# The first pass of a four-layer graph kernel: the column that two groups share, from a one-hot matmul instead of the placed buffer

## The chip, the cores and the metric

One core of a Trainium2 chip runs the whole program. The metric is the device time of one execution in microseconds (us); the kernel before has a median of 3438.66 us in three runs. The engines are TensorE (PE, with its weight loads shown apart as PEld), VectorE (DVE), ScalarE (ACT), GpSimd (POOL) and SyncE (SP, which issues DMAs).

## The reference

A graph of N = 3125 nodes with 128 features and 100,000 edges, sorted by destination, goes through four layers. Cut to what matters:

```python
h = relu(layernorm(x)); x = x + L0(h)   # sum over edges of w * h[src], per destination and one of 8 types; a matrix per type
h = relu(layernorm(x)); x = x + L1(h)   # sum over edges of w * h[src] per destination, divided by the degree; one matrix
h = relu(layernorm(x)); x = x + L2(h)   # two rounds of means per destination and one of 10 types; a matrix per type
h = relu(layernorm(x)); x = x + L3(h)   # mean of h[src] per destination; one matrix; rows normalised
```

L1 needs the same edge weights and the same edges as L0, so the sum of L1 can be a dense product with a matrix A, where A[s, d] is the sum of the weights of the edges from node s to node d.

## The kernel before

Edges are laid out as 784 tiles of 128, one edge per partition; two tiles are a group, so there are 392 groups of 256 edges. Because edges are sorted by destination and a node has some 32 of them, the destinations of a group lie in a window of 14 consecutive nodes (WIN) that begins with the destination of its first edge (`base`). Eight groups are a ring (RING), sixteen are one turn of the loops and finish 128 destination nodes (BODY).

There are four stages: a first pass with gathers (pass 0, which computes L0 and builds A), a dense pass (pass 1, which computes L1 with A), and two more passes with gathers (2 and 3, the two rounds of L2; pass 2 also builds counts for L3). The change acts in pass 0 and in the preparation before it.

In pass 0 each group goes through these steps, written out by hand for each engine and tied by semaphores:

- POOL (`pool_fast`, gather at L530) fetches the source rows of the group's two tiles from memory by indirect DMA, up to eight groups ahead. It waits for the indices, which ACT copies for two groups at a time (`act_stage_pair`, L682) once TensorE has used the slots.
- DVE (`dve_build`, L1299) builds one-hots three groups ahead (LAG): `oh` (type and place in the window, times the weight, 112 wide, L1319) and `a_oh_w` (upper part of the source number and place in the window, times the weight, 25 x 14 = 350 wide, L1337). Before the latter it waits for the adjacency product of four groups earlier.
- ACT (`act_build`, L650) builds `lo_oh_w`, the one-hot of the source number modulo 128, in two steps: distances (L657) and a rectification (L667). Also three groups ahead; there are slots for four groups.
- TensorE (`pe_group`, L928) multiplies gathered rows by `oh` (L938; counts at L945) and `lo_oh_w` by `a_oh_w` (L962). The second product is the group's part of A: 128 x (25 blocks x 14 columns) in PSUM.
- DVE (`dve_add`, L1343) adds the first product to a ring of sums (L1353). ACT (`act_place`, L669) copies the second product into the buffer `abuf` at the group's column (L675).
- After each ring of eight groups SP (`sp_flush_ring`, L399) writes the buffer's 96 columns to the matrix A in memory (L406, 1200 KB); two buffers take turns.

The last destination of a group is often the first of the next, and the next group's placement overwrites that column. So the column has to be carried over. In pass 0 this is a third matmul into the first column of every block (L967), with the identity as weights and the column of the placed buffer as the moving operand. TensorE therefore waits for the preceding group's placement, and needs the column's number in a register: it reads four numbers from `carry_row` at every fourth group (`loads`, L644, called in `pe_gather_pass`). In pass 2 the same column comes from a matmul of the preceding tile's one-hots, with a one-hot of the upper source number (`c_oh`, 25 wide) as the moving operand; its keys `ckey` are -1 where an edge does not share the column.

The waits in question are, in pass 0 (ai = 0, adj_done starts at OHRING = 4):

```python
act.wait_ge(adj_done, g + (ai * NG + 1))            # L660, ahead of the rectification for group g
act.wait_ge(adj_done, g + (OHRING + ai * NG + 1))   # L672, ahead of the placement of group g
pe.wait_ge(placed, g + (ai * NG + 1))               # L956, ahead of the product: bank of two groups ago
pe.wait_ge(placed, g + (ai * NG + BANKS))           # L966, ahead of the carry: the preceding group
```

On ACT the order in one group is: finishing steps of the preceding 128 nodes, `act_build` for group g+3, `act_place` for group g, and after every second group `act_stage_pair` (`act_pass02`, L752). On DVE: finishing steps (at group 1 of a turn the copy of 128 finished nodes out of the ring and its clearing, L606 and L609), `dve_build` for group g+3, `dve_add` for group g; the offsets into the ring are read four at a time (L646) at groups 0, 4, 8 and 12 of a turn. TensorE does the products with the eight type matrices (L999) before group 5 of a turn.

Of the kernel before, what the change touches and what calls it, by code (L numbers as in the profile page):

```python
# [18 lines left out]
I32 = mybir.dt.int32  # L19
# [34 lines left out]
PE_LOADS = {0: 4}  # L54
# [14 lines left out]
def graph_layers(nc, x_in, src_in, dst_in, base_in, type8_in, logit_in, w_in, comp_in, bases_in,  # L69
# [30 lines left out]
    with ctx:  # L100
        def sb(name, shape, dt=F32):
            return ctx.enter_context(nc.sbuf_tensor(name, shape, dt))
# [56 lines left out]
        carry_row = sb("carry_row", [1, NG], I32)  # L159
# [37 lines left out]
        pieces = carve(PIECES * PIECE * CHUNK).rearrange("p (s b n) -> p s b n", s=PIECES, n=CHUNK)  # L197

# [451 lines left out]
        def act_build(act, k, g, u):  # L650

            ai = BUILDS[k]

            act.wait_ge(lo_ready, g + ai * (NG + LAG))
            act.sem_inc(act_go, 1)
            for j in range(GT):
                act.activation(dist[:, j, :], iota[:, 0:P], ACT.Abs,  # L657
                               bias=neglo[:, bass.ds(GT * g + j, 1)]).then_inc(dist_ready, 1)
            act.wait_ge(dist_ready, GT * g + (GT * ai * (NG + LAG) + GT))
            act.wait_ge(adj_done, g + (ai * NG + 1))  # L660
            if k == 0:
                s = (u % OHRING) * GT
                lo = lo_oh_w[:, s:s + GT, :]
            else:
                s = (u % RING) * GT
                lo = lo_oh_c[:, s:s + GT, :]
            act.activation(lo, dist[:, :, :], ACT.Relu, bias=ones, scale=-1.0).then_inc(lo_ready, 1)  # L667
# [260 lines left out]
        def pe_group(pe, k, g, u, ring_no, parity, carry):  # L928
# [34 lines left out]
            if carry is not None and k == 0:  # L963

                before = parity if u % RING else 1 - parity
                pe.wait_ge(placed, g + (ai * NG + BANKS))  # L966
                last = pe.matmul(first, ident[:, :], abuf[:, :, before, bass.ds(carry, 1)],  # L967
                                 start=False, stop=True)
            elif carry is not None:

                s = (u * GT - 1) % (RING * GT)
                last = pe.matmul(first, lo_oh_c[:, s, :], c_oh[:, u // HALF, u % HALF, :].unsqueeze(2),
                                 start=False, stop=True)
# [44 lines left out]
        def pe_gather_pass(pe, k):  # L1018
            def ring_turns(g, ring_no, parity, b=None, first_turn=0):
                carries = [None] * RING  # L1020
                for u in range(RING):
                    if k == 2:
                        carries[u] = 0
                    if k == 0 and u % PE_LOADS[k] == 0:
                        n = PE_LOADS[k]
                        carries[u:u + n] = loads(carry_row, g + u, n, mybir.EngineType.PE, CAP - 1)
# [272 lines left out]
        def dve_build(dve, k, g, slot):  # L1299
# [27 lines left out]
            dve.wait_ge(adj_done, g + (ai * NG + 1))  # L1327
            if ai and slot % HALF == 0:
# [245 lines left out]
        def dve_fast(dve):  # L1574

            link(dve.tensor_copy(place_row[:, :], off_f[0:1, :]))
            link(dve.tensor_copy(carry_row[:, :], place_row[:, :]))
            starts_f = base_f[0:1, 0:NG].rearrange("p (i u) -> p i u", u=RING)[:, :, 0]
            link(dve.tensor_tensor(okb[0:1, 0:ITER - 1], starts_f[:, 1:], starts_f[:, 0:ITER - 1], ALU.subtract))
            link(dve.tensor_copy(carry_row[:, :].rearrange("p (i u) -> p i u", u=RING)[:, 1:, 0],  # L1580
                                 okb[0:1, 0:ITER - 1]))
# [18 lines left out]
            link(dve.tensor_tensor(base_row[:, 0:NG], base_f[0:1, 0:NG], okb[0:1, :], ALU.add))  # L1600
            mark(dve.scalar_tensor_tensor(akey[:, 0:NT], hi_f, float(WIN), local[:, 0:NT], ALU.mult, ALU.add))
# [171 lines left out]
        def _(dve):  # L1773
# [49 lines left out]
            link(dve.scalar_tensor_tensor(okb, off_f, float(CAP - WIN), okb, ALU.is_le, ALU.mult))  # L1823
# [80 lines left out]
```

## Time and profile before

| what | value |
|---|---|
| median of three runs | 3438.66 us (3431.58, 3438.66, 3450.05) |
| the profiled execution | 3445.07 us, its span 3443.2 us |
| busy in the span: PE | 2473.3 us (72%) |
| PEld (weight loads, beside PE) | 1753.7 us (51%) |
| DVE | 2091.9 us (61%) |
| ACT | 1559.1 us (45%) |
| POOL | 2295.7 us (67%) |
| granted clock of TensorE, mean | 0.812 of full speed |
| chain that ended last, largest | POOL L530 28%, DMA of the gathers 18% |

The span runs from the first to the last instruction; the execution's own time is 1.9 us longer. Busy shares are averages over four stages that differ: in the first third of the span, which is pass 0, TensorE is the busiest engine, in the last two thirds POOL is. The chain is followed back from the last instruction, at each step to what released it; a row "issue" in it is time in which the engine waited for nothing that the profile shows.

### The profile page before, as it was taken

The page shows a single profiled execution, that of the slowest core. Times are in us where ns is not written, and L with a number is a line of the kernel's source. Part 1 is how long each engine was busy: PE and PEld are TensorE (multiplying, and loading weights), DVE is VectorE, ACT ScalarE, POOL GpSimd, SP SyncE. Part 2 cuts the span into 40 slices and gives each one's busy share as a digit, 9 for nine tenths or more (in the row PEclk, how much of TensorE's full clock was granted, in tenths as well). Part 3 has the DMA queues.
Part 4 walks back from the last instruction along what each step waited for, and adds up shares of the span by engine and source line. Part 5 has one row for each costly group of instructions (what it writes and reads, how often), then busy time and mean ns, then how long its engine had stood idle before and what let it go on. Part 6 is the DMA issues. An engine that isn't in the chain of part 4 may idle for free.

```text
span 3443.2 us, 69247 instructions
## 1 busy us (share of the span) xinstructions
PE 2473.3 (72%) x11594; PEld 1753.7 (51%) x11641; DVE 2091.9 (61%) x7308; ACT 1559.1 (45%) x4317; POOL 2295.7 (67%) x2379
## 2 busy tenths in 40 slices
PE   0888888898888997766666666665666666666566
PEld 0666666666666644545445444443444444444443
DVE  7766766676666624566666666665355555555556
ACT  1555655565555413666666666662122222222221
POOL 4676776777766402777777777774777777777770
PEclk9999999999999997677766777776577777777775
DMA  3678777777788883222222222211222212212121
GB/s 120 88 107 103 103 105 101 105 106 99 105 127 124 126 294 115 54 54 54 54 54 54 54 55 54 54 53 47 53 53 53 53 53 52 53 52 53 53 53 24
DMA packets 276078, 272.87 MB, mean 79 GB/s; under 512 B 200662, under 2 KB 217568, under 8 KB 275680
## 3 DMA queue, kind: packets, MB, share of 16 engines
q1 hardware_dynamic: 200544, 116.23, 21.0%
q0 software_dynamic: 75264, 154.29, 20.2%
q14 instruction: 254, 2.08, 0.2%
q8 instruction: 16, 0.26, 0.0%
HBM read 203.75 MB, written 66.61 MB: 79 GB/s over the span
## 4 chain that ended last, share of the span: by engine, by line
POOL 28%; issue 22%; PE 21%; DMA 18%; DVE 5%; ACT 2%; DVEq 1%; ACTq 1%; POOLq 0%; SPq 0%; PEldq 0%
POOL work L530 28%; DMA work<-node_table,stage 18%; PE bank L962 6%; PE bank L938 5%; PE bank L1139 4%; PE bank L1003 2%; PE bank L999 1%; DVE agg L1406 1%; ACT stage L682 1%; PE bank L1066 1%; DVE agg L606 1%; DVEq L646 1%; PE bank L967 1%; ACTq L646 0%; PE bank L945 0%
## 5 line engine op out<-in xcount | busy, mean ns | idle before, releaser
L530 POOL DMA_INDIRECT work<-node_table,stage x2352 | 2284.8, 971 | 1066.6 <-issue 831.2
L938 PE MATMUL bank<-work 128*128 128x140 f32 (+1 forms) x4704 | 1171.8, 369 | 759.9 <-DMA work<-node_table,stage 372.2
L938 PEld LDWEIGHTS bank<-work 128*128 128x128 f32 x4704 | 851.6, 239 | 1031.1 <-issue 457.6
L962 PE MATMUL bank<-agg 128*128 128x350 f32 (+1 forms) x2352 | 839.3, 470 | 0.0
L1321 DVE TENSOR_SCALAR work<-iota,key 128x140 f32<-128x140 f32 x1580 | 409.3, 300 | 354.3 <-issue 267.3
L675 ACT ACTIVATE agg<-bank 128x350 f32 x784 | 372.2, 475 | 552.0 <-PE bank L967 323.3
L657 ACT ACTIVATE agg<-iota,agg 128x128 f32<-128x128 f32 x1580 | 540.4, 391 | 169.8 <-issue 129.5
L1353 DVE TENSOR_TENSOR agg<-agg,bank 128x140 f32 (+1 forms) x1176 | 336.1, 286 | 430.9 <-PE bank L938 376.8
L962 PEld LDWEIGHTS bank<-agg 128*128 128x128 f32 (+1 forms) x2352 | 375.5, 173 | 122.6 <-issue 9.5
L667 ACT ACTIVATE agg<-agg,cols 128x256 f32<-128x256 f32 (+1 forms) x790 | 401.6, 508 | 29.5
L682 ACT ACTIVATE stage<-src 128x4 int32 (+1 forms) x588 | 115.4, 196 | 652.8 <-PE bank L938 652.8
L1337 DVE TENSOR_SCALAR agg<-iota,agg,weight 128x350 f32<-128x350 f32 x790 | 342.7, 476 | 86.6 <-PE bank L967 76.1
L1319 DVE TENSOR_SCALAR work<-iota,key,weight 128x112 f32<-128x112 f32 x790 | 239.0, 356 | 194.6 <-issue 183.1
L1340 DVE TENSOR_SCALAR agg<-iota_h,agg 128x350 bf16<-128x350 f16 x790 | 234.3, 338 | 0.0
L1406 DVE SCALAR_TENSOR_TENSOR agg<-bank,inv,agg 128x128 f32<-128x128 f32 (+1 forms) x500 | 175.3, 351 | 75.2 <-DVE agg L1406 11.6
L967 PEld LDWEIGHTS bank<-agg,ident 128*128 128x128 f32 x782 | 147.9, 194 | 103.5 <-issue 34.4
L1003 PE MATMUL bank<-wts,agg 128*128 128x128 f32 (+1 forms) x1000 | 154.3, 323 | 5.1 <-DVE agg L1377 5.1
L1066 PE MATMUL bank<-agg 128*128 128x512 bf16 (+1 forms) x458 | 146.0, 434 | 15.4 <-DVE hb L1451 9.2
L1003 PEld LDWEIGHTS bank<-wts,agg 128*128 128x128 f32 (+1 forms) x1000 | 147.3, 231 | 7.4 <-issue 5.9
L1139 PE MATMUL bank<-agg,hb 128*128 128x512 f32 (+3 forms) x350 | 143.5, 558 | 6.1 <-ACT agg L838 6.1
L967 PE MATMUL bank<-agg,ident 128*128 x782 | 123.6, 246 | 1.9 <-ACT agg L675 0.8
L703 ACT ACTIVATE cols<-f_mv,cols 128x1 f32<-128x1 f32 (+1 forms) x75 | 22.0, 294 | 224.4 <-DVE f_mv L1420 173.0
(167 smaller groups left out, 1499.4 us busy)
## 6 DMA issues: line engine op xcount, KB each, us to landing
adjacency_weights<-agg SPq DMA_DIRECT2D x49, 1200.0 KB
agg<-adjacency_weights SPq DMA_DIRECT2D x30, 1280.0 KB, 6.2
work<-node_table,stage POOLq DMA_INDIRECT x2352
agg<-in_logits SPq DMA_DIRECT2D x1, 3920.0 KB, 15.1
node_table<-work SPq DMA_DIRECT2D x48, 64.0 KB
out<-x SPq DMA_DIRECT2D x6, 256.0 KB
node_table<-hb SPq DMA_DIRECT2D x4, 320.0 KB
agg<-adjacency_weights SPq DMA_DIRECT2D x5, 132.5 KB, 2.5
```

What stands on the lines that cost most here:

```text
L530: return pool.indirect_dma_start(dst, None, table, bass.IndirectOffsetOnAxis(ap=index, axis=0))
L657: act.activation(dist[:, j, :], iota[:, 0:P], ACT.Abs, bias=neglo[:, bass.ds(GT * g + j, 1)]).then_inc(dist_ready, 1)
L667: act.activation(lo, dist[:, :, :], ACT.Relu, bias=ones, scale=-1.0).then_inc(lo_ready, 1)
L675: act.activation(to, bank[2 + u % BANKS][:, 0:NB * WIN].rearrange("p (b n) -> p b n", n=WIN), ACT.Copy).then_inc(placed, 1)
L938: last = pe.matmul(ps[:, 0:n], msg[:, s, :], oh[:, s % (OHRING * GT), 0:n], start=(j == 0), stop=(j == GT - 1))
L962: last = pe.matmul(pa, lo, a, start=(j == 0), stop=(j == GT - 1 and carry is None))
L967: last = pe.matmul(first, ident[:, :], abuf[:, :, before, bass.ds(carry, 1)], start=False, stop=True)
L1003: last = pe.matmul(bank[5 + r // 4][0:m, (r % 4) * F:(r % 4 + 1) * F], S[:, r, 0:m], wts[:, r, :], start=True, stop=True)
L1139: last = pe.matmul(bank[0][:, 0:w], hb[0:m, a, :], pieces[0:m, p, i, 0:w], start=(a == 0), stop=(a == NB - 1))
L1321: last = dve.tensor_scalar(o, iota[:, 0:n], key[:, c], None, ALU.is_equal)
L1337: last = dve.tensor_scalar(a_oh_w[:, s, :], iota[:, 0:NB * WIN], akey[:, c], weight[:, c], ALU.is_equal, ALU.mult)
L1353: dve.tensor_tensor(win, win, ps[:, 0:slices * WIN].rearrange("p (r n) -> p r n", n=WIN), ALU.add).then_inc(acc_done, 1)
```

## The change

The carried column of pass 0 is made as in pass 2. DVE builds one more one-hot per group, `c_oh_w` (25 wide, times the weight of the last edge of the preceding group); TensorE multiplies the preceding tile's `lo_oh_w` by it. TensorE no longer waits for the preceding placement and no longer reads column numbers, so `carry_row`, its preparation and `PE_LOADS` go. Since a slot of `lo_oh_w` is now read by one more group, ACT's rectification waits for one more group. In the preparation `place_row` takes a group whose first edge is beyond its base into account, and the check on offsets is one stricter.

```diff
@@ buffers @@
-        carry_row = sb("carry_row", [1, NG], I32)
...
+        c_oh_w = slots(carve(RING * NB), NB)
@@ act_build @@
-            act.wait_ge(adj_done, g + (ai * NG + 1))
+
+            act.wait_ge(adj_done, g + (ai * NG + (2 if k == 0 else 1)))
@@ pe_group @@
-            if carry is not None and k == 0:
-
-                before = parity if u % RING else 1 - parity
-                pe.wait_ge(placed, g + (ai * NG + BANKS))
-                last = pe.matmul(first, ident[:, :], abuf[:, :, before, bass.ds(carry, 1)],
-                                 start=False, stop=True)
-            elif carry is not None:
-
-                s = (u * GT - 1) % (RING * GT)
-                last = pe.matmul(first, lo_oh_c[:, s, :], c_oh[:, u // HALF, u % HALF, :].unsqueeze(2),
-                                 start=False, stop=True)
+            if carry is not None:
+
+                if k == 0:
+                    lo, c = lo_oh_w[:, (u * GT - 1) % (OHRING * GT), :], c_oh_w[:, u, :]
+                else:
+                    lo, c = lo_oh_c[:, (u * GT - 1) % (RING * GT), :], c_oh[:, u // HALF, u % HALF, :]
+                last = pe.matmul(first, lo, c.unsqueeze(2), start=False, stop=True)
@@ pe_gather_pass @@
-                    if k == 2:
+                    if k in BUILDS:
                         carries[u] = 0
-                    if k == 0 and u % PE_LOADS[k] == 0:
-                        n = PE_LOADS[k]
-                        carries[u:u + n] = loads(carry_row, g + u, n, mybir.EngineType.PE, CAP - 1)
@@ dve_build @@
             dve.wait_ge(adj_done, g + (ai * NG + 1))
+            if ai == 0 and not (isinstance(g, int) and g == 0):
+                dve.tensor_scalar(c_oh_w[:, slot % RING, :], iota[:, 0:NB], ckey[:, bass.ds(g, 1)],
+                                  weight[:, bass.ds(GT * g - 1, 1)], ALU.is_equal, ALU.mult)
@@ dve_fast @@
-            link(dve.tensor_copy(place_row[:, :], off_f[0:1, :]))
-            link(dve.tensor_copy(carry_row[:, :], place_row[:, :]))
-            starts_f = base_f[0:1, 0:NG].rearrange("p (i u) -> p i u", u=RING)[:, :, 0]
-            link(dve.tensor_tensor(okb[0:1, 0:ITER - 1], starts_f[:, 1:], starts_f[:, 0:ITER - 1], ALU.subtract))
-            link(dve.tensor_copy(carry_row[:, :].rearrange("p (i u) -> p i u", u=RING)[:, 1:, 0],
-                                 okb[0:1, 0:ITER - 1]))
...
+            link(dve.tensor_tensor(place_row[:, :], off_f[0:1, :], okb[0:1, :], ALU.add))
@@ the check on offsets @@
-            link(dve.scalar_tensor_tensor(okb, off_f, float(CAP - WIN), okb, ALU.is_le, ALU.mult))
+            link(dve.scalar_tensor_tensor(okb, off_f, float(CAP - WIN - 1), okb, ALU.is_le, ALU.mult))
```

## Rows read from the trace of the kernel before

**Rows 1.** Stages: length, busy time (instructions) of PE, PEld, DVE, ACT, POOL; clock, DMA share, GB/s.
```profile
86.00:1205.00 1119.00, 984.89 (x5157) 710.69 (x5156) 758.65 (x2469) 639.53 (x1814) 756.29 (x768) 0.97 0.79 107
...
1300.00:2300.00 1000.00, 680.60 (x3228) 489.86 (x3227) 611.65 (x2351) 615.92 (x1760) 721.60 (x743) 0.72 0.21 57
```

**Rows 2.** Waits, 86 to 1205 us: who waited for whom, us together, times, longest.
```profile
POOL work L530 <- ACT stage L682: 121.6, 70, 18.1
...
PE bank L938 <- issue: 83.4, 101, 1.7
DVE agg L1337 <- PE bank L967: 76.1, 133, 2.1
...
DVE agg L1353 <- PE bank L945: 47.2, 39, 2.9
...
PEld bank L967 <- issue: 34.4, 82, 1.0
```

**Rows 3.** Chain of waits, 86 to 1205 us: shares by line.
```profile
by line: DMA work<-node_table,stage 29.6%; issue 19.4%; PE bank L962 15.7%; POOL work L530 11.0%; PE bank L938 6.8%; PE bank L999 2.9%; DVE agg L606 1.7%; DVEq L646 1.6%; PE bank L967 1.6%; PE bank L1139 1.5%; PE bank L945 1.3%; DVE work L1
```

**Rows 4.** Chain of waits in one turn, 615 to 665 us: start, length, what.
```profile
615.22 0.16 ACT stage L682
...
622.65 13.72 DMA work<-node_table,stage
...
638.69 0.09 DVE agg L1337
...
639.80 2.40 issue
...
646.06 1.27 DVE agg L606
...
650.16 0.67 PE bank L938 x4
```

**Rows 5.** Timeline of SP, 612 to 660 us: start, length, two writes of the buffer.
```profile
619.96 22.39 SPq L406 DMA_DIRECT2D adjacency_weights<-agg  x2
```

**Rows 6.** The stretches during and after that write, columns as in rows 1.
```profile
620.00:636.40 16.40, 13.71 (x72) 9.49 (x70) 11.71 (x38) 11.14 (x32) 12.70 (x13) 1.00 1.04 121
636.40:642.00 5.60, 4.53 (x24) 3.31 (x25) 1.90 (x6) 2.17 (x7) 4.05 (x5) 1.00 0.23 66
```

**Rows 7.** Chain of waits: first and last of ten stops between L967 and L938.
```profile
95.02 0.30 issue
...
1033.49 0.42 issue
```

**Rows 8.** Timeline of ACT, 600 to 602 us: rectification and placement.
```profile
600.70 0.51 ACT L667 ACTIVATE agg<-agg,cols 128x256 f32<-128x256 f32 x1
601.11 0.44 ACT L675 ACTIVATE agg<-bank 128x350 f32 x1
```

**Rows 9.** Timeline of DVE, 614 to 617 us: start, length, operation.
```profile
614.05 0.15 DVE L1390 TENSOR_REDUCE invdeg<-bank 128x10 f32 x1
614.13 0.15 DVE L1391 TENSOR_SCALAR inv<-bank 128x10 f32 x1
...
615.28 0.59 DVE L1319 TENSOR_SCALAR work<-iota,key,weight 128x112 f32<-128x112 f32 x2
615.78 0.83 DVE L1337 TENSOR_SCALAR agg<-iota,agg,weight 128x350 f32<-128x350 f32 x2
616.53 0.28 DVE L1353 TENSOR_TENSOR agg<-agg,bank 128x126 f32 x1
```

**Rows 10.** Groups of DVE's preparation by line, 40 to 95 us: count, busy, mean ns.
```profile
L1600 DVE TENSOR_TENSOR base_row<-agg 1x392 int32<-1x392 f32 x1 | 0.6, 555 | 0.0
...
L1577 DVE COPY carry_row<-place_row 1x392 int32<-1x392 int32 x1 | 0.4, 352 | 0.0
L1576 DVE CAST place_row<-agg 1x392 int32<-1x392 f32 x1 | 0.4, 351 | 1.0 <-issue 1.0
...
L1579 DVE TENSOR_TENSOR agg<-agg 1x48 f32<-1x48 f32 x1 | 0.2, 231 | 0.0
L1580 DVE CAST carry_row<-agg 1x48 int32<-1x48 f32 x1 | 0.2, 199 | 0.0
```

More of the change, by code:

```diff
@@ L53 @@
 AT_ONCE = 4
-PE_LOADS = {0: 4}
 PASSES = 5
```

## The prediction

> **What bounds the kernel now.** I read the table of stages first. The first pass fills the stretch from 86 to 1205 us, 1119 us for 392 groups of 256 edges, and only there does the change act; TensorE's matmul row is busy 985 us of it, at a granted clock of 0.97, that is at its 2.4 GHz level nearly throughout, and DVE and POOL are each busy some 757 us [rows 1]. A busiest engine is not yet the bound, so the list of waits came next: TensorE stood still 83.4 us before a group's first matmul with nothing to wait for (101 stops: its sequencer was reading four carry offsets into registers, or jumping back in its loop), and the weight load of the carry matmul stood 34.4 us. But POOL waited 121.6 us for gather indices, and DVE 123.3 us for TensorE [rows 2]. Everyone waits for someone; the chain of waits must say what closes the loop.
>
> Over the whole pass the largest share of that chain is a gather on its way to landing, 29.6% or 331 us, against 1.6% for the carry matmul [rows 3]. One turn of the loop (16 groups) shows how it closes [rows 4]. ACT stages indices at 615.22; POOL issues gathers, and the one that starts at 622.65 lands 13.72 us later; TensorE works it off, DVE takes over at 638.69; DVE ends its loop, reads ring offsets and starts the next turn (2.40 us of that is the jump); it copies the finished 128 nodes out of the ring from 646.06, and only after its next two groups does TensorE continue, at 650.16. From there it is groups 3 to 5 of the turn, and ACT stages again. So the chain runs DVE, TensorE, ACT, POOL, DMA, TensorE, DVE, about once a turn. The gather is late because of the buffer's write to memory: the write is issued at 619.96 [rows 5], and the DMA engines then show a share of 1.04 for 16.4 us and 0.23 afterwards [rows 6]. Writes come from the placed buffer after the eighth and sixteenth group of a turn.
>
> **The change, part by part.** Its sum is made against the profiled execution, 3445.07 us, which lies 6.4 us above the median of the three runs, 3438.66.
>
> TensorE loses its register reads in this pass (16 offsets a turn) and the wait for the preceding group's placed window. At most that frees 83.4 + 34.4 us of standing still [rows 2]. On the chain, however, its stops before a group's first matmul occur ten times in the whole pass, from 0.30 us at 95.02 to 0.42 us at 1033.49, together 4.5 us [rows 7]. Elsewhere they lie beside the DVE head or are followed by the wait for a late gather. I take **-4.5 us**. The matmul itself stays: one more stationary load and 25 columns, in fp32 as before.
>
> ACT moves one step. Before, the second activation that builds the low one-hot of group g+3 may run while TensorE still works on group g; then ACT waits for group g and places it. Now that activation waits for group g as well, since its slot is read once more by the next group's carry. It is queued ahead of the placement, so placement, index staging and the write of the buffer all come later by one such step: from 600.70 to 601.11 is 0.41 us from its start to the placement's [rows 8]. The bounds are zero, where ACT has work to catch up on, and its own 0.51 us. I take 0.41, because in the turn of the chain ACT stands ready. What is queued behind it: the staging that POOL waits for, and on SP the write. Both move together, so a gather and the write that delays it keep their distance. The chain has one such hop for each late gather; 331 us at some 15 us each are 22. **+9.0 us**.
>
> DVE adds one operation a group, 128x25, two scalars per partition, ahead of the two that build the wide one-hot. The trace has none of that width. The bounds: 0.08 us from start to start of two tiny operations (614.05 to 614.13), and 0.375 us, half of the 0.75 us between the two 350-wide operations and what follows them. The nearest is the 112-wide pair with the same two operators, 0.50 us for two: I take **0.25 us** each [rows 9]. The Trainium skill speaks here too (VectorE: DVE Perf Modes, The TRN2 errata): a fixed cost an instruction, about 150 cycles measured, whatever the width; with 25 elements that would be an estimate of 0.18 us, and 8.1 us in place of the term below. The trace agrees in so far as the price grows little from 112 to 350 columns (0.25 to 0.375 us); its two tiny operations, 0.08 us apart, speak against it. In an ordinary group these operations cost nothing: a group takes DVE from 615.28 to 616.53 and one addition of 0.28, under 1.6 us [rows 9], against 1119/392 = 2.85 us a group. On the chain there are three in each DVE head: the last group of a turn and the first two of the next. Copies out of the ring are 1.7% of the chain, 19.0 us, at 1.27 each 15 heads [rows 3, 4]. 15 x 3 x 0.25 = **+11.3 us**.
>
> Before the loops, three operations on carry offsets go (0.352, 0.231 and 0.199 us); a cast (0.351) is replaced by an addition like the 0.555 us one [rows 10]: **-0.6 us**. A stricter limit on the offsets and the freed tile cost nothing.
>
> Sum: -4.5 + 9.0 + 11.3 - 0.6 = +15.2 us. On the profiled execution that is 3460; on the median **3454 us**, slower by 0.4%. What a measurement of this kernel can tell from no change is about 0.5%, 17.2 us.
>
> **The rivals.**
>
> (a) Faster: TensorE sets the pace. If its stops push the staging of indices later turn by turn, removing them gives up to 83.4 us, well inside the 121.6 us that POOL now waits for indices [rows 2]: about 3355 us. It decides from the point at which TensorE's stops lie between a placement and the next staging. For it: the highest busy time, 88% of the stretch [rows 1]. Against it: ten stops on the chain of 101 [rows 2, 7]. The Trainium skill leans this way (Perfetto Trace Analysis, Identifying the Most-Contended Engine and Optimization Strategy): find the most occupied engine, then close its gaps, though it warns that TensorE's busy time flatters it.
>
> (b) Slower in every turn: the heads and hops that are off the chain now are only just off it. Then 23 turns pay 3 x 0.25 + 0.41 = 1.16 us, 26.7 less 5.1 saved: about 3460, and with 0.375 us an operation 3469.
>
> (c) DVE becomes the bound: 392 x 0.25 = 98 us, some 3537, if the 123.3 us in which it waits for TensorE [rows 2] are not there when the operations come. They mostly are.
>
> (d) Nothing: ACT and DVE steps vanish beside late gathers, if the end of the write is set by something else than its start; then -5.1 us or nothing, 3434 to 3439.
>
> **How the numbers follow.** Forecast 0.42, of which 0.12 over the bound of 17.2 us; (a) 0.17; (b) 0.18; (c) 0.07; (d) 0.16. Faster by over 0.5%: (a), 0.17. Slower by over 0.5%: 0.12 + 0.18 + 0.07 = 0.37. Within: 0.30 + 0.16 = 0.46. The lower bounds of all costs (two operations of 0.08 in 15 heads, ACT nothing) leave 2.4 - 5.1, about 3436; the upper ones (23 turns of 3 x 0.375 + 0.51) are +37.6, 3476. The range 3425 to 3485 takes these in, with a weak form of (a) and of (c), and leaves out the rest of both, 0.20 in all.
>
> **What would show it.** In the changed profile: TensorE's stops before a group's first matmul fall well below 83.4 us in this pass, while its waits for gathers rise; the second one-hot activation starts only after the carry matmul and the placement follows it by 0.41 us; the new DVE operation takes about 0.25 us from start to start, and the chain goes through it three times a turn; POOL's wait for indices does not fall. If POOL's wait falls by tens of microseconds, (a) is right and I read a slack where there was none. If DVE's waits for TensorE vanish, it is (c). Other stages should keep their lengths.

## The result and the profile after

The changed kernel takes 3453.96 us (median of 13 runs, 3438.84 to 3462.68), the kernel before 3433.34 us in the runs beside it: ratio 1.006, with a 95% interval of 1.0046 to 1.0074. It is slower by some 20 us, just over the 0.5% that can be told from no change. A second measurement on another chip (e11 below) gave 1.0078.

The profiled execution of the changed kernel took 3462.68 us, its span is 3460.8 us. First the stages, to set beside [rows 1] (the same columns):

```profile
86.00:1205.00 1119.00, 973.38 (x5121) 718.04 (x5120) 813.21 (x2848) 604.40 (x1812) 762.95 (x768) 0.93 0.77 105
1300.00:2300.00 1000.00, 699.03 (x3192) 494.76 (x3190) 605.51 (x2324) 608.45 (x1734) 713.54 (x730) 0.70 0.22 59
```

DVE's busy time rises by 55 us and its count by 379: that is the new operation. TensorE's falls because the dense stage that follows now starts at 1199.0 us, not 1186.6, so that less of it lies ahead of 1205. The number to stop at is the granted clock, 0.93 in place of 0.97. With two levels, 1.2 and 2.4 GHz, a mean of 0.97 means about 6% of these 1119 us at the lower one, 67 us; 0.93 means 14%, 157 us.

Where the 17.6 us between the two profiled spans arise is read from POOL's first and last gather of the third stage. In the kernel before (start, length, operation):

```profile
1352.25 0.94 POOL L530 DMA_INDIRECT work<-node_table,stage  x1 [182.37 <-issue]
...
2351.26 0.94 POOL L530 DMA_INDIRECT work<-node_table,stage  x1 [0.30 <-issue]
```

and in the changed one:

```profile
1364.29 0.94 POOL L529 DMA_INDIRECT work<-node_table,stage  x1 [182.49 <-issue]
...
2368.84 0.94 POOL L529 DMA_INDIRECT work<-node_table,stage  x1 [0.30 <-issue]
```

The third stage starts 12.0 us later: that is the first pass, whose last gathered product moved from 1179.91 to 1192.82 us (first to last it takes 1110.5 us in place of 1095.6). The third stage itself takes 1004.6 us in place of 999.0, another 5.5 us, although the change does not touch it. The last pass is as long as before.

The waits of the first pass (86 to 1205 us; who waited for whom, us together, times, longest), to set beside [rows 2]:

```profile
ACT agg L667 <- PE bank L969: 375.7, 229, 9.2
...
POOL work L529 <- ACT stage L682: 124.3, 70, 17.4
PE bank L938 <- DMA work<-node_table,stage: 115.9, 37, 6.9
DVE agg L1349 <- PE bank L945: 88.3, 29, 6.4
...
DVE work L1312 <- issue: 75.5, 68, 2.3
DVE agg L1322 <- PE bank L969: 75.4, 63, 2.2
...
PE bank L962 <- ACT agg L675: 17.9, 45, 0.8
...
PE bank L938 <- issue: 7.2, 1, 7.2
```

TensorE's own stops fell from 83.4 us to 7.2. Its waits for gathers were 39.6 us before (33 times, longest 2.7) and are 115.9 us now (37 times, longest 6.9). The sums are 123.0 and 123.1 us: **the time it no longer spends reading registers, it spends waiting for gathers**, and in longer pieces. POOL's wait for indices, 121.6 us before, has not fallen.

The chain of waits of the same stretch, by line, against [rows 3]:

```profile
by line: DMA work<-node_table,stage 35.6%; PE bank L962 18.2%; POOL work L529 13.4%; issue 13.2%; PE bank L938 6.8%; ACTq L645 3.1%; PE bank L969 1.8%; PE bank L945 1.3%; PE bank L995 1.1%; ACT agg L656 0.9%; ACT agg L675 0.8%; DVE wts L127
```

The gathers have grown from 29.6% to 35.6%. DVE's copy out of the ring (1.7% before, now L605) is no longer among the lines that stand in the row; ACT's register reads (L645) have come in. One hop as TensorE lives through it, from its timeline (start, length, operation, idle time before it):

```profile
632.08 0.68 PE L938 MATMUL bank<-work 128*128 128x112 f32 x4
...
634.24 0.46 PE L938 MATMUL bank<-work 128*128 128x112 f32 x2
640.00 0.77 PE L938 MATMUL bank<-work 128*128 128x112 f32 x2 [5.31 <-DMA work<-node_table,stage]
640.71 0.20 PE L945 MATMUL bank<-n_oh,t_oh 128*10 128x14 bf16 x2
640.83 2.70 PE L962 MATMUL bank<-agg 128*128 128x350 f32 x4
...
647.86 1.45 PE L962 MATMUL bank<-agg 128*128 128x350 f32 x4
```

and the granted clock (third number from the right) of the stretches around it:

```profile
620.00:634.00 14.00, 13.76 (x76) 10.14 (x75) 12.33 (x46) 9.89 (x31) 10.91 (x11) 1.00 0.85 101
634.00:640.00 6.00, 0.69 (x5) 0.41 (x3) 2.46 (x9) 1.82 (x5) 4.48 (x6) 0.98 1.04 123
640.00:643.40 3.40, 3.40 (x9) 2.18 (x10) 0.88 (x3) 0.00 (x0) 1.58 (x2) 0.50 0.28 75
643.40:647.00 3.60, 3.60 (x14) 2.60 (x13) 1.82 (x6) 1.53 (x5) 1.01 (x2) 0.55 0.00 0
647.00:649.20 2.20, 2.20 (x15) 1.64 (x13) 1.23 (x4) 1.44 (x4) 1.90 (x2) 1.00 0.24 60
```

TensorE stood 5.31 us, and the groups just after it run at 1.2 GHz: the four 350-wide matmuls take 2.70 us where they take 1.45 at full clock. These are the last groups before the next write of the buffer. In the corresponding ring before, the late gathers cost it stops of 0.85 and 1.34 us, 0.41 and 1.05 us of its own lie ahead and behind, and the clock stays at 1.00 [rows 6].

ACT and DVE around one group. ACT's timeline:

```profile
603.28 0.51 ACT L667 ACTIVATE agg<-agg,cols 128x256 f32<-128x256 f32 x1 [0.77 <-PE bank L969]
603.70 0.44 ACT L675 ACTIVATE agg<-bank 128x350 f32 x1
```

The rectification now waits for the carry matmul, and the placement follows 0.42 us later. DVE's timeline:

```profile
604.56 0.29 DVE L1322 TENSOR_SCALAR agg<-iota,agg,weight 128x25 f32<-128x25 f32 x1
604.76 0.98 DVE L1333 TENSOR_SCALAR agg<-iota,agg,weight 128x350 f32<-128x350 f32 x2
```

The new operation costs 0.20 us from start to start. One row of the page was not looked for in the prediction: the queue that carries instruction code, first before, then after (packets, MB, share):

```profile
q14 instruction: 254, 2.08, 0.2%
```

```profile
q14 instruction: 36, 0.29, 0.0%
```

A packet is 8 KB. Before, some five arrive in every turn of the first pass and again in the third stage; after, none arrives in the steady part of either.

### The profile page after: what moved, and what is told of

It reads as the page before. It is cut to its first block, busy times and chain, and to the rows that moved or that the text cites. A ratio compares the mean times of both kernels' runs of the same rounds, so it can differ in the third digit from the quotient of the medians.

```text
span 3460.8 us, 68456 instructions
## 1 busy us (share of the span) xinstructions
PE 2506.1 (72%) x11640; PEld 1780.2 (51%) x11640; DVE 2147.6 (62%) x7699; ACT 1526.4 (44%) x4317; POOL 2308.2 (67%) x2379
## 4 chain that ended last, share of the span: by engine, by line
PE 22%; POOL 22%; DMA 21%; issue 18%; DVE 8%; ACT 3%; ACTq 3%; DVEq 2%; POOLq 0%; SPq 0%; PEldq 0%
POOL work L529 22%; DMA work<-node_table,stage 21%; PE bank L962 7%; PE bank L938 7%; PE bank L1132 4%; DVE agg L1402 3%; ACTq L645 2%; PE bank L999 1%; ACT agg L656 1%; ACT stage L682 1%; PE bank L969 1%; DVEq L645 1%; PE bank L1059 1%; ACT agg L675 1%; DVE agg L1336 1%
## 5 line engine op out<-in xcount | busy, mean ns | idle before, releaser
L938 PE MATMUL bank<-work 128*128 128x140 f32 (+1 forms) x4704 | 1204.6, 375 | 738.9 <-DMA work<-node_table,stage 436.3
L938 PEld LDWEIGHTS bank<-work 128*128 128x128 f32 x4704 | 869.5, 243 | 1011.8 <-issue 418.8
L962 PE MATMUL bank<-agg 128*128 128x350 f32 (+1 forms) x2352 | 860.5, 480 | 18.0 <-ACT agg L675 17.9
L1349 DVE TENSOR_TENSOR agg<-agg,bank 128x140 f32 (+1 forms) x1176 | 337.4, 287 | 556.4 <-PE bank L938 459.8
L962 PEld LDWEIGHTS bank<-agg 128*128 128x128 f32 (+1 forms) x2352 | 384.8, 177 | 147.4 <-issue 38.6
L1333 DVE TENSOR_SCALAR agg<-iota,agg,weight 128x350 f32<-128x350 f32 x790 | 333.3, 464 | 0.0
L1312 DVE TENSOR_SCALAR work<-iota,key,weight 128x112 f32<-128x112 f32 x790 | 238.3, 355 | 115.9 <-issue 75.5
L969 PEld LDWEIGHTS bank<-agg 128*128 128x128 f32 (+1 forms) x1173 | 205.3, 175 | 130.4 <-issue 13.8
L969 PE MATMUL bank<-agg 128*128 128x25 f32 (+1 forms) x1173 | 206.6, 229 | 0.0
L1322 DVE TENSOR_SCALAR agg<-iota,agg,weight 128x25 f32<-128x25 f32 x394 | 130.4, 331 | 76.0 <-PE bank L969 75.4
L1059 PE MATMUL bank<-agg 128*128 128x512 bf16 (+1 forms) x504 | 161.3, 442 | 9.4 <-DVE hb L1447 9.4
```

What stands on the lines that cost most here:

```text
L938: last = pe.matmul(ps[:, 0:n], msg[:, s, :], oh[:, s % (OHRING * GT), 0:n], start=(j == 0), stop=(j == GT - 1))
L962: last = pe.matmul(pa, lo, a, start=(j == 0), stop=(j == GT - 1 and carry is None))
L969: last = pe.matmul(first, lo, c.unsqueeze(2), start=False, stop=True)
L1333: last = dve.tensor_scalar(a_oh_w[:, s, :], iota[:, 0:NB * WIN], akey[:, c], weight[:, c], ALU.is_equal, ALU.mult)
L1349: dve.tensor_tensor(win, win, ps[:, 0:slices * WIN].rearrange("p (r n) -> p r n", n=WIN), ALU.add).then_inc(acc_done, 1)
```

## The experiments

Three causes stood against each other: the place of DVE's loop code (reloaded or not; theory A in the expectations), the new steps on ACT and DVE, and TensorE's clock after long stops (theory C). The runs were made in three sets, each on a chip of its own; e1 to e4, e5 to e8 and e9 to e12 share their runs of the kernel before (medians 3440.09, 3491.42 and 3431.84 us), and each ratio is against those. The one diff that recurs, tiny operations in the preparation, has no other work than to push DVE's loops to another place.

The chip of e5 to e8 is not like the other two. The kernel before is 51 to 60 us slower on it, and the packets of the queue that carries the buffer's write, the same in number, take a larger share of the span (packets, MB, share; first e5, then e11):

```profile
q1 hardware_dynamic: 200544, 116.23, 23.2%
```

```profile
q1 hardware_dynamic: 200544, 116.23, 21.2%
```

e6 and e7 have 23.0 and 22.7%, e1 to e4 and e10 20.8 to 21.3%. The plain changed kernel was not run on that chip, so how much it would lose there no run shows, and a ratio of e5 to e8 is not to be set beside one from another chip.

**e1: the kernel before, with DVE's code moved.** 55 tiny operations in the preparation, on a tile of their own, push the loops to another place.

```diff
+            for i in range(55):
+                dve.memset(pad[:, i:i + 1], 0.0)
             dve.wait_ge(x_loaded, 16 * 2)
```

> The kernel before with 55 tiny DVE memsets ahead of everything, while DVE waits for the first load; so DVE's loops lie where they lie in the changed kernel. Theory A (the place of the loop in DVE's code decides whether it is loaded again at every turn): instruction packets on queue 14 fall from 254 to about 40, DVE's idle time before its first one-hot operation with nothing to wait for falls from 183 us to about 80, and the time falls by 10 to 35 us (ratio 0.990 to 0.997), less than the 2.4 us a turn x 23 since late gathers take some back. Theory B (the loads ceased because of what the change does on DVE or TensorE): packets stay near 254 and the ratio is 0.998 to 1.002.

Measured: 3431.71 us, ratio 0.9981 (0.9964 to 0.9999), 35 code packets. Its wait row has DVE's stop at the start of a group fall from 183.1 us (90 times, longest 4.8):

```profile
DVE work L1320 <- issue: 113.5, 74, 2.1
```

So the reloads hang on where the loop lies, not on what is in it. They are worth little, some 6 us of the whole. By the traces the first pass gains more, 1080.0 us in place of 1095.6, and the third stage loses again, 1004.3 in place of 999.0.

**e2: the changed kernel, with DVE's code moved** by 73 operations, to where it is reloaded.

```diff
+            for i in range(73):
+                dve.memset(pad[:, i:i + 1], 0.0)
```

> The changed kernel with 73 such memsets, so that DVE's loops end where they ended before, modulo 128 instructions. Theory A: packets return to about 250, DVE's idle time before the first one-hot operation to 150 us or more, and the ratio to the kernel before rises from 1.006 to 1.010 to 1.016 (the DVE term of the prediction's sum then counts too). Theory B: packets stay near 36 and the ratio stays near 1.006.

Measured: 3466.47 us, 1.0079 (1.0056 to 1.0101), 255 packets, where 1.010 to 1.016 was expected. The reloads are back; what they add to 1.006 lies inside the spread of the two intervals. The change's 20 us are therefore not due to the place of its code, which if anything helps it. With the reloads DVE's head is back on the chain of the first pass too: the copy out of the ring has 1.5% of it, and the new operation 10.7 us in 61 pieces.

**e3: the changed kernel, ACT placing first.** ACT places group g before the rectification for group g+3.

```diff
@@ act_build, after the two distances @@
+            if between is not None:
+                between()
             act.wait_ge(dist_ready, GT * g + (GT * ai * (NG + LAG) + GT))
@@ act_pass02 @@
-                    act_build(act, k, g + u + LAG, u + LAG)
...
+                    act_build(act, k, g + u + LAG, u + LAG, place if k == 0 else None)
```

> The changed kernel, but ACT places group g ahead of the rectification for group g+3, both still behind the same wait. If the 0.41 us by which placement, staging and the write come later is what costs (one hop a late gather, about 28 on the chain of the changed kernel): 9 to 19 us less than the changed kernel, ratio to the kernel before 1.000 to 1.003. If the extra DVE operation or the late gathers alone cost: ratio stays 1.005 to 1.007.

Measured: 3452.6 us, 1.0045 (1.0028 to 1.0061). The interval overlaps that of the changed kernel. ACT's hop is at most a small part of the loss; the clock stays at 0.93 in the first pass.

**e4: the kernel before, with ACT's later wait alone.**

```diff
-            act.wait_ge(adj_done, g + (ai * NG + 1))
+            act.wait_ge(adj_done, g + (ai * NG + (2 if k == 0 else 1)))
```

> The kernel before, with nothing changed but ACT's wait ahead of the rectification (one group later, as in the change). By the prediction's sum the ACT term alone is +9.0 us, ratio 1.0026. If ACT's step is the whole of the loss: +20 us, 1.006. If it vanishes beside late gathers: 0.999 to 1.001.

Measured: 3430.03 us, 0.9975 (0.996 to 0.999). A step that was to cost 9 us costs nothing, and may gain a little. Why it would gain was not settled.

**e5: the changed kernel, TensorE kept busy.** Two matmuls of no use (fp32, 128x512, into a free bank) ahead of the two tiles of each ring at which a late gather is waited for; the last line has TensorE wait once for the operands that POOL prepares.

```diff
+                if k == 0 and u in (5, 6) and j == 1 - (u - 5):
+                    for _ in range(2):
+                        pe.matmul(bank[6][:, :], ident[:, :], iota[:, :], start=True, stop=True)
                 pe.wait_ge(gathered[s], ring_no * 16 + 16 * (gi * ITER + 1))
...
+            pe.wait_ge(pool_prep, POOL_PREP)
```

> The changed kernel with useless work added: in each ring TensorE does two fp32 matmuls of 128x512 into an unused bank ahead of the gathers that come late (sixth group's second tile, seventh group's first), some 1 us each by the 350-wide ones, so 4 us a ring and 196 us of TensorE's time in all. Theory C (TensorE stands still for 5 us at late gathers, is granted 1.2 GHz for what follows, and the following groups are on the chain): the time at the lower clock in the first pass falls from 164 us to under 80 and the whole time falls by 5 to 25 us below the changed kernel, ratio 0.998 to 1.004. Theory D (the clock does not matter, the extra DVE operation or the waits do): the added work shows or hides, ratio 1.006 to 1.03.

Measured: 3485.9 us, 0.9985 (0.9968 to 1.0001). Beside the kernel before on this chip nothing is lost. The first pass (columns as in rows 1), the wait for gathers and the chain:

```profile
86.00:1205.00 1119.00, 1062.32 (x5357) 736.60 (x5356) 802.46 (x2776) 588.96 (x1765) 753.13 (x763) 0.99 0.84 101
```

```profile
PE bank L941 <- DMA work<-node_table,stage: 31.7, 25, 3.6
```

```profile
by line: DMA work<-node_table,stage 35.0%; PE bank L965 24.6%; PE bank L941 9.0%; PE bank L939 7.3%; issue 6.9%; ACTq L645 3.6%; PE bank L998 3.0%; PE bank L972 2.4%; PE bank L948 2.0%; POOL work L529 1.7%; ACT agg L675 1.0%; ACT agg L656 0
```

The gathers still have 35.0% of the chain, but TensorE meets them at full clock, 0.99 in the mean: work in place of standing still holds the clock up. That it gains time is not shown. The added products themselves (L939) are 7.3% of the chain, some 82 us; in rings where TensorE meets no late gather they make it the bound, 23.3 us from write to write; and the first pass takes 1145.9 us, against 1110.5 and 1100.3 of the changed kernel without them on the faster chips.

**e6: the changed kernel, TensorE held back again** by the four register reads every fourth group and the wait for the preceding placement; the matmul from one-hots stays.

```diff
             if carry is not None:
 
                 if k == 0:
+                    pe.wait_ge(placed, g + (ai * NG + BANKS))
                     lo, c = lo_oh_w[:, (u * GT - 1) % (OHRING * GT), :], c_oh_w[:, u, :]
...
                     if k in BUILDS:
                         carries[u] = 0
+                    if k == 0 and u % 4 == 0:
+                        loads(place_row, g + u, 4, mybir.EngineType.PE, CAP - 1)
```

> The changed kernel with TensorE's four register reads at every fourth group and its wait for the preceding placement put back (values unused), so that only TensorE's freedom is undone. Theory C: its single long stop at the late gather is broken up, lower clock falls from 164 us towards 75, ratio 0.997 to 1.002. If the loss is DVE's operation (prediction): TensorE's part is hidden, ratio stays 1.005 to 1.008. If TensorE's freedom was worth something: above 1.008.

Measured: 3495.87 us, 1.0005 (0.9984 to 1.0025). Here too nothing is lost beside the kernel before on this chip, though DVE's operation and ACT's wait are still there. Its waits:

```profile
PE bank L938 <- DMA work<-node_table,stage: 84.1, 47, 5.1
...
PE bank L938 <- issue: 59.0, 79, 6.5
```

The clock is between the two kernels, 0.95. Both ratios, of e5 and e6, are clear of the intervals of 1.006 and 1.0078, but those come from other chips, and on this one the change alone may cost less. So e5 and e6 agree with theory C and do not show it; e11 does more.

**e7: the kernel before with DVE's operation alone**, its result unused, and 69 tiny operations that keep the loops where they are reloaded.

```diff
             dve.wait_ge(adj_done, g + (ai * NG + 1))
+            if ai == 0 and not (isinstance(g, int) and g == 0):
+                dve.tensor_scalar(c_oh_w[:, slot % RING, :], iota[:, 0:NB], ckey[:, bass.ds(g, 1)],
+                                  weight[:, bass.ds(GT * g - 1, 1)], ALU.is_equal, ALU.mult)
```

> The kernel before with DVE's extra one-hot operation a group, read by nobody, and with 69 tiny memsets ahead so that the loop still ends where it did modulo 128 instructions and is loaded again at every turn. By the prediction's sum +11.3 us, ratio 1.0033 (bounds 1.0007 to 1.0055). If late gathers set the pace of every ring: 0.999 to 1.001. If DVE's operation is the whole loss: 1.006.

Measured: 3528.41 us, 1.0103 (1.0075 to 1.0132), 255 packets. 37 us, more than the whole change, for 392 operations of 0.20 us of which most lie beside other work, and more than any of the three expectations. e10 asks the same with the code in place, on another chip.

**e8: the changed kernel with the buffer's write cut into five**, issued 0, 2, 3, 5 and 6 groups after the ring's end instead of all at once.

```diff
-            sp.wait_ge(placed, RING * r + (BANKS + RING))
...
-            sp.dma_start(adj[:, :, bass.ds(base, CAP)], abuf[:, :, parity, :]).then_inc(flushed, 16)
+            last = isinstance(r, int) and r == ITER - 1
+            for p, later in enumerate(SPREAD):
+                sp.wait_ge(placed, RING * r + (BANKS + RING + (0 if last else later)))
...
+                bs = slice(p * PIECE, (p + 1) * PIECE)
+                sp.dma_start(adj[:, bs, bass.ds(base, CAP)], abuf[:, bs, parity, :]).then_inc(flushed, 16)
```

> The changed kernel with the write of the placed buffer cut into five DMAs of five blocks each, issued 0, 2, 3, 5 and 6 groups after the ring's last placement instead of at once; the last ring's at once. If the whole write ahead of the gathers is what makes them 10 to 15 us late and so sets the pace of each ring (22 us): waits for gathers in the first pass fall from 116 us to under 40, the ring falls to POOL's 16 gathers of 1.28 us, 20.5 us, and the time by 30 to 80 us, ratio 0.98 to 0.997. If the DMA engines' total load sets it: 1.003 to 1.008.

Measured: 3376.66 us, 0.9671 (0.9645 to 0.9696), better than the 0.98 to 0.997 expected, in part because before is slow on this chip. The gathers of over 10 us are gone from the chain; TensorE still waits 60.6 us for gathers (59 times, longest 3.4), not the under 40 expected. Against the profile of the changed kernel, which is from another chip, POOL's wait for indices falls from 124.3 us to 33.2 and the first pass takes 1020 us in place of 1110 (first to last gathered product). The write delays the gathers issued behind it, and the gathers delay the next write; spread the write, and this loop is gone.

**e9: the kernel before with the write cut in the same way.**

```diff
+            for p, later in enumerate(SPREAD):
+                sp.wait_ge(placed, RING * r + (BANKS + RING + (0 if last else later)))
```

> The kernel before, with the write cut into five as in e8 and nothing else. Theory L (late gathers hide both the change's gain and its cost): with them gone, POOL's own pace closes the loop in both kernels, so this comes within 0.005 of e8's 0.967, and the carry as such is worth nothing either way. Rival (the freed TensorE and the unreloaded DVE loop do pay once nothing hides them): the four offset reads, the wait for the placement and the code reloads (2.4 us a turn at the jump, 24 turns) come onto the chain, and this gives 0.975 to 0.990, so that the change is worth 0.8 to 2.3 per cent on top of a cut write.

Measured: 3428.46 us, 0.9987 (0.9973 to 1.0001). The late gathers are gone here too, and yet nothing is gained. The chain of a turn, 612 to 665 us, by line (L943 is the product of gathered rows, L967 that of the adjacency, L972 the carry):

```profile
by line: PE bank L967 54.7%; PE bank L943 21.8%; issue 8.7%; PE bank L972 6.4%; PE bank L950 4.8%; PE bank L1004 3.5%; PE bank L1005 0.3%
```

Every piece of it lies on TensorE; "issue" are its own stops. Over the whole pass TensorE's lines have 81% and issue 12%, and no gather stands on the chain. Its waits (it waits for no gather any more):

```profile
PE bank L943 <- issue: 111.1, 116, 5.8
```

So before the change two bounds stood at almost the same height: the loop of write and late gather, and TensorE with its stops. In e9 a turn takes some 44 us on TensorE alone: 16 groups of 2.16 us, 2 us for the products with the type matrices, 4.5 us of stops, and some 2 us because the clock is 0.95. Take away the late gathers, and TensorE is the bound; take away the stops, and it is the late gathers. The first expectation falls. Its rival has the right mechanism; its ratio of 0.975 to 0.990 does not come, since it was set against e8's 0.967 from the slower chip, but the worth that it gives the change on top of a cut write, 0.8 to 2.3%, does (e12).

**e10: DVE's operation alone, code kept in place.** The edit of e7, with 124 tiny operations in place of 69.

```diff
+            for i in range(124):
+                dve.memset(pad[:, i:i + 1], 0.0)
```

> The kernel before with the 25-wide DVE operation, its result unused, and DVE's loops moved to where their code stays loaded. Against e1 (0.998, moved without the operation). By the prediction's term (11 us, or 9 at the measured 0.2 us an operation): 1.000 to 1.002. If the 37 us of e7 belonged to the operation whatever the place of the code: 1.007 to 1.010. If the rows on code packets show under 60 the code stayed loaded; otherwise this run tells nothing new.

Measured: 3425.11 us, 0.9965 (0.9946 to 0.9984), 35 packets. Beside e1's 0.9981 the operation costs nothing that can be measured. e7's 37 us came with reloads, but also on the chip with the slower write; which of the two makes the difference is not shown.

**e11: the changed kernel again.** No edit.

> The changed kernel as it is, as the reference for the other three on this chip. 1.006 as before (1.003 to 1.009); the share of the first pass at the low clock well above that of the kernel before.

Measured: 3457.57 us, 1.0078 (1.0053 to 1.0104); 0.93 of the clock in the first pass. On this one chip, e10 and e11 differ by the carry matmul, TensorE's freedom, ACT's wait and the preparation, and by 32.5 us; the first pass takes 1070.1 us in e10 and 1100.3 in e11. Two rings show where that comes from. In both, half a group and two whole ones are left when the late gather has landed, up to the ring's last carry matmul (columns as in rows 1; e10 after a stop of 1.02 us, then e11 after one of 4.58):

```profile
733.98:740.41 6.43, 6.43 (x34) 4.63 (x34) 4.64 (x18) 3.24 (x9) 3.39 (x5) 1.00 0.19 55
```

```profile
948.85:957.43 8.58, 8.58 (x35) 6.14 (x36) 3.95 (x13) 2.97 (x9) 4.32 (x6) 0.72 0.15 41
```

In 27 rings of e10 TensorE waits for a late gather, and in 14 of these the clock is lower on the way from there to the ring's last carry matmul; in e11 it is 34 and 26. Against the time that as many groups take at full clock in these traces (4.3 to 6.4 us), the longer ways add up to some 26 us in e10 and 51 in e11, an estimate; the difference is the greater part of the 30 us. ACT's later wait has a part too: from the ring's last carry matmul to the write it is 1.05 us in e10 and 1.35 in e11 (medians), some 10 us over 34 late rings if all of it counts. e4, where it is 1.35 as well, lost nothing by it; so ACT's share stays open.

**e12: e8 and e3 together**, the changed kernel with the write cut and ACT placing first.

```diff
+            for p, later in enumerate(SPREAD):
+                sp.wait_ge(placed, RING * r + (BANKS + RING + (0 if last else later)))
...
+            if between is not None:
+                between()
```

> The changed kernel with the write cut into five (e8) and ACT placing group g ahead of the rectification for group g+3 (e3). Theory L: ACT's step is hidden beside late gathers in e3, and with the write cut POOL still waits 33 us for ACT's staging, so up to that comes back: 0.958 to 0.965. Rival (POOL's own work sets the pace): same as e8, 0.965 to 0.969.

Measured: 3372.41 us, 0.9817 (0.9795 to 0.9839). It beats both kernels on its chip, before by 59 us and after (e11) by 85. The ratio is not to be set beside e8's: before was slower on that chip, while e8's own 3376.66 us is nearly this time. Placing first gives nothing to speak of: POOL's wait for indices is 37.5 us here and 33.2 in e8. The chain of a turn shows a part of what closes the loop now:

```profile
635.75 4.45 DMA work<-node_table,stage
...
643.70 0.94 POOL work L534
...
648.78 4.72 DMA work<-node_table,stage
...
660.10 1.38 PE bank L973 x4
661.61 0.52 PE bank L949 x4
662.25 1.38 PE bank L973 x4
```

A gather on this stretch lands within 4.7 us (13.72 in [rows 4]; 9.0 is the longest on the chain of the pass), and between 660 and 682 us TensorE runs group after group at 2.16 us. Over the whole pass POOL's gathers have the largest share of the chain, 27.4%, which is what the rival expected. Against e9 this is 56 us less: that is what the change is worth once nothing hides it, with the code that is no longer reloaded and ACT's new order in that sum. A version of e9 with its code moved was not tried, so the shares stay open.

## Why the prediction was right, and which of its steps were not

The time, 3454 forecast and 3453.96 measured, and the range are right; against the kernel before in the same runs the loss is 20.6 us where 15.2 were forecast, and it falls just beyond the bound of 0.5%, the side that had 0.37 against 0.46 for "within". That the two times agree to the microsecond is luck: the kernel before was 5.3 us faster in these runs than the median that the forecast starts from, and the loss 5.4 us larger. **The sum was nearly right and its terms were not**: TensorE's has the wrong sign, DVE's comes to nothing, ACT's cannot be told from nothing, and the loading of code is missing.

*TensorE's stops, -4.5 us.* The reading was right that the stops lay beside a late gather: the two sums of 123 us show it. The step "Elsewhere they lie beside the DVE head or are followed by the wait for a late gather", taken as costing nothing either way, is the one that failed. Merged into one wait, they let the clock fall, and the groups that lead to the next write run at 1.2 GHz. e10 against e11 puts the whole at +32 us, of which some 25 can be read from the groups behind late gathers; e5 and e6, on a chip without the changed kernel beside them, agree but do not show it. The Trainium skill (TensorE: Matmul & The Clock Gate, HAM oscillation) describes the pattern, an array that loses its clock again at every wait for a transfer; the clock rows around 640 us agree, 1.00 before the stop and 0.50 after it. The prediction had read 0.97 "nearly throughout" and did not ask what would become of it.

*ACT's step, +9.0 us.* Its size, 0.41 us, was measured as 0.42 in the row above, and as 0.30 on the way to the write (1.35 us for 1.05). In time it does not show: e4 has the wait alone at 0.9975, and what e3 gets back by undoing it lies inside the intervals.

*DVE's operation, +11.3 us.* The price was 0.20 us, not 0.25; the estimate of 0.18 us from the Trainium skill (VectorE: DVE Perf Modes, The TRN2 errata) was nearer. The larger error is the place: DVE's head has all but left the chain. Its 2.40 us jump was in large part the reload of code, which the prediction took for a fixed cost of the loop. In the changed kernel the copy out of the ring has 0.2% of the chain (1.7% before, 1.3% in e1); with the reloads back (e2) it has 1.5% again and the new operation 10.7 us, 2.5 times a turn, close to the 11.3 us and three times forecast. So the term was read rightly for a loop that is reloaded, and the changed kernel's is not. With the code in place the operation is free (e10). e7's 37 us are far above rival (b)'s 0.25 us each; why so much was not settled (the clock there is 0.94, the chip the one with the slower write).

*Preparation, -0.6 us.* The first gathered product starts at 82.29 us, from 84.27: 2.0 us gained, of a term too small to matter.

*Missing: code loading,* by its place worth some -6 us (e1), which the change received by chance: it hid a part of what TensorE's clock costs.

*The rivals.* (a), TensorE sets the pace, was ruled out by the chain, and rightly for this change: POOL's wait for indices stayed (121.6 and 124.3 us). But its mechanism stood right behind the late gathers, as e9's chain shows. The rule of the Trainium skill that leaned this way (Perfetto Trace Analysis, Optimization Strategy) is thus borne out only once the write is cut: alone the closed gaps come with a loss of 20 us, with a cut write they are part of 56 us gained. (b)'s time of 3460 was near too, for other reasons. (c) did not come: DVE's waits for TensorE (L1322, L1349) are 75.4 and 88.3 us, from 76.1 and 47.2. (d) had the outcome for ACT's and DVE's steps, which do not show in time beside late gathers, but not the time itself.

*What would show it.* Right: stops gone, waits for gathers up, rectification after the carry matmul, POOL's wait unchanged. Wrong: the operation three times a turn on the chain, and "other stages should keep their lengths": the third took 5.5 us more.

## What to carry to other kernels

Stops taken from an engine that waits for a late transfer anyway moved into that wait here; look at what the longer wait does to TensorE's clock, and at the transfer first. Where a chain names one bound, ask what the next one would be: here two of nearly the same height hid each other, and each change alone gave nothing or a loss while both together gave 1.8%. A right total proves no term of its sum; runs of single parts test them, each beside its reference on the same chip.

## What was not expected of the hardware

- **Code place.** DVE's loops are reloaded in 8 KB packets at every turn or not at all, depending on where they lie: 254, 35, 36, 255, 255 and 35 packets in before, e1, after, e2, e7 and e10. 55 operations of preparation, which do nothing else, make the difference. The Trainium skill (Advanced Engine Details and Errata, ISA Cache) gives an engine other than TensorE 32 KB for code in a few large lines, by which a loop could fit or not by where it begins; the runs agree in kind; that a loop was cut at such a line was not measured.
- **The third stage is faster with reloads.** It takes 999.0 us before and 1000.0 in e9 (254 and 256 packets), and 1004.6, 1003.3 and 1005.0 in after, e10 and e11 (36, 35 and 35). On the chip of e1 to e4 it is the same: 999.2 and 998.6 with reloads (e2, e4), 1004.3 and 1003.8 without (e1, e3). On that of e5 to e8 the gap is smaller (1003.0 in e7, 1004.7 in e5). The cause is open.
- **A large write holds up gathers on another queue.** In [rows 4 to 6] a gather issued 2.7 us after the write lands 13.72 us later, when the write ends; with five pieces spread over six groups, the longest on the shown stretch is 4.72 us, on the whole chain 9.0. By the Trainium skill (DMA: Bandwidth & Descriptors, Queues, rings and completion order) an engine alternates between queues packet by packet; that alone would not have a gather land only when a write ends, and here it did. By the trace some 75 packets of the gathers start among those of the write, from 625 to 633 us, and some 300 from 633 to 637, when the write's are nearly done.
- **Useless matmuls hold the clock up.** e5 computes 196 products of 512 columns that nobody reads, four a ring, and the granted clock of the first pass is 0.99, where it is 0.93 in the same kernel without them (after, e11). Whether that pays in time is not shown.
